# A graph network kernel on one core: the second attention's first round ahead of the last normalised tiles

### What is the reference?

```python
def _L1_gnn_ref(...):            # GRU, 3 layers
    A = (adj != 0).astype(x.dtype)
    for i in range(L):
        m = jnp.einsum('bnd,de->bne', h, weight[i])
        aggr = jnp.einsum('bst,bsd->btd', A, m)
        h = _gru_cell(aggr, h, w_ih, w_hh, b_ih, b_hh)
    return h
def _L2_gnn_ref(...):            # "the second attention"
    Wh = jnp.einsum('bnd,de->bne', h, W)
    e = leaky_relu((Wh @ a1)[:, :, None] + (Wh @ a2)[:, None, :], negative_slope=0.2)
    e = jnp.where(adj > 0, e, NEG_INF)
    alpha = jax.nn.softmax(e, axis=-1)
    return jax.nn.elu(jnp.einsum('bij,bjd->bid', alpha, Wh))
x = _layernorm(x + _L0_gnn_ref(x, adj, ...))
x = _layernorm(x + _L1_gnn_ref(x, adj, ...))     # the second normalisation
x = _layernorm(x + _L2_gnn_ref(x, adj, ...))
x = _layernorm(x + _L3_gnn_ref(x, adj, ...))
```

### What does the change do?

TensorE issues round 0 of the second attention right behind the GRU stage's last full round, ahead of the transposes of tiles 11 to 15 and the sum of tile 15. Tiles 12 and 13 are transposed at the head of round 1 and tiles 14 and 15 at the head of round 2, in the PSUM banks 2 and 3. ScalarE does its part of round 0 (two copies) behind the normalisation of tile 11, then tiles 12 and 13 are normalised, then comes round 1, then tiles 14 and 15 are normalised, then round 2. DVE no longer waits for all tiles to be normalised.

```diff
--- before.py
+++ after.py
@@ -263,9 +263,11 @@
                     body(i * 2 + h, h, lambda k: True)
             for j in range(last, n + 2):
                 body(j, j % 2, lambda k: j - k < n, lambda u: with_norm(j, u))
-            for j in range(n + 2, n + 5):
-                for u in range(2):
-                    with_norm(j, u)
+
+        def left_over(i):
+
+
+            return [NG - 4 + 2 * (i - 1) + u for u in range(2)] if i in (1, 2) else []
 
         def gru_first(body):
 
@@ -443,6 +445,14 @@
 
             def second_attention(i, live):
                 S = G2
+                for u, g in enumerate(left_over(i)):
+                    eng.wait_ge(L1["norm"], at(g))
+                    if i == 1:
+                        eng.wait_ge(L1["y"], ALL)
+                        eng.wait_ge(L1["xt"], at(NG - 5))
+                    else:
+                        eng.wait_ge(S["whev"], at(u))
+                    x_transpose(flat(X[:, g]), 2 + u).then_inc(L1["tr"], 1)
                 if live(5):
                     for u in range(2):
                         g = (i - 5) * 2 + u
@@ -460,6 +470,8 @@
                             last = mm(PS[:, u, cols(b)], TF(g)[:, cols(b)], V1[:], start=False)
                         last.then_inc(S["e"], 1)
                 if live(1):
+                    for g in left_over(i):
+                        eng.wait_ge(L1["xt"], at(g))
                     for u in range(2):
                         g = (i - 1) * 2 + u
                         eng.wait_ge(S["whev"], at(g, 2))
@@ -555,13 +567,13 @@
             pipelined(eng, PAIRS, 3, first_attention, (gru_0, gru_1))
             eng.wait_ge(G0["tev"], ALL)
             gru_pipelined(eng, gru_round, norm_step)
-
-            eng.wait_ge(L1["xt"], ALL)
-
+            eng.wait_ge(L1["xt"], at(1))
+            second_attention(0, lambda k: k <= 0)
+            norm_step(PAIRS - 1, 1, 1, lambda k: k >= 0)
             eng.wait_ge(GR["kq"], ALL)
+            eng.wait_ge(GR["t2"], at(LAYERS * NG - 1))
             mm(PS[:, 7, 0:NG], ones[:], ksum[:]).then_inc(s_ksum, 1)
-
-            for i in range(PAIRS):
+            for i in range(1, PAIRS):
                 second_attention(i, lambda k: k <= i)
 
 
@@ -721,6 +733,9 @@
 
             def second_attention(i, live):
                 S = G2
+                for u, g in enumerate(left_over(i)):
+                    eng.wait_ge(L1["tr"], at(g))
+                    copy(TF(g), PS[:, 2 + u, :]).then_inc(L1["xt"], 1)
                 if live(2):
                     eng.wait_ge(S["rden"], at(i - 2))
                     for u in range(2):
@@ -852,8 +867,23 @@
                                               bias=shift[:, h, k:k + 1], scale=rstd[:, h, k:k + 1])
                     last.then_inc(S["norm"], 1)
 
+            def second_norm(g):
+                p, h, u = g // 2, g // 2 % 2, g % 2
+                eng.wait_ge(L1["shift"], at(p))
+                for b in range(GB):
+                    k = u * GB + b
+                    last = eng.activation(X[:, g, b, :], HT[:, g, cols(b)], ACT.Identity,
+                                          bias=shift[:, h, k:k + 1], scale=rstd[:, h, k:k + 1])
+                last.then_inc(L1["norm"], 1)
+
+            second_attention(0, lambda k: k <= 0)
+            norm_step(PAIRS - 1, 1, 1, lambda k: k >= 0)
+            second_norm(NG - 3)
             eng.preload_act_table(ACT.Exp)
-            for i in range(PAIRS):
+            second_attention(1, lambda k: k <= 1)
+            for u in range(2):
+                second_norm(NG - 2 + u)
+            for i in range(2, PAIRS):
                 second_attention(i, lambda k: k <= i)
 
             def edge_weights(g, scores, weights, used):
@@ -1120,13 +1150,13 @@
             pipelined(eng, PAIRS, 3, first_attention, gru_first(gru_round))
             gru_pipelined(eng, gru_round, norm_step)
 
+            norm_step(PAIRS - 1, 1, 1, lambda k: k >= 0)
             eng.wait_ge(s_ksum, 1)
             eng.tensor_reduce(kall[:], PS[:, 7, 0:NG], AX.X, ALU.add).then_inc(s_kred, 1)
             eng.wait_ge(s_kred, 1)
 
             eng.tensor_scalar(other[:], kall[:], 0.25 * B * P * P, None, ALU.is_gt).then_inc(s_other, 1)
 
-            eng.wait_ge(L1["norm"], ALL)
             for i in range(PAIRS):
                 second_attention(i, lambda k: k <= i)
```

### What does the profiler show before the change?

How to read it: one execution, slowest core, us unless ns; L and a number is a source line. 1 busy time by engine, 2 the same in 40 slices (tenths; PEclk the granted TensorE clock), 3 DMA queues, 4 the chain that set the end, 5 groups by cost and what they waited for, 6 DMA issues and landing times.

```text
span 586.4 us, 11462 instructions
## 1 busy us (share of the span) xinstructions
PE 467.1 (80%) x3195; PEld 320.1 (55%) x3195; DVE 472.0 (80%) x1094; ACT 425.7 (73%) x990; POOL 317.7 (54%) x320
## 2 busy tenths in 40 slices
PE   1677998975689999999999899864999786665762
PEld 1555777763345555555455455433788675555651
DVE  2992999998469888888889988872269999889882
ACT  3884897883468888677667599887498888535884
POOL 1000166566266666656666567772057767756772
PEclk9977998977899999999999899975899999779885
DMA  8940000000012332233220000000000000001233
GB/s 224 296 109 1 2 1 3 1 0 0 1 37 54 61 64 54 56 66 59 54 54 18 0 2 2 1 1 1 2 1 2 1 1 1 1 0 37 73 94 89
DMA packets 62734, 22.33 MB, mean 38 GB/s; under 512 B 36576, under 2 KB 62688, under 8 KB 62688
## 3 DMA queue, kind: packets, MB, share of 16 engines
q1 hardware_dynamic: 61200, 21.05, 15.8%
q10 hardware_dynamic: 1488, 0.72, 0.5%
HBM read 9.18 MB, written 4.19 MB: 23 GB/s over the span
## 4 chain that ended last, share of the span: by engine, by line
PE 33%; DVE 31%; POOL 10%; issue 7%; ACT 6%; DVEq 1%; POOLq 0%; ACTq 0%
PE PS L331 33%; DVE X L938 7%; POOL ipow L1226 6%; DVE stats L912 5%; DVE WK L902 3%; ACT WK L851 2%; DVE WK L1061 2%; DVE mdif L902 2%; ACT TP L635 2%; DVE mdif L917 2%; POOL WK L1256 1%; POOL WK L1253 1%; DVE HT L1081 1%; DVE gmx L1012 1%; DVE stats L1113 1%
## 5 line engine op out<-in xcount | busy, mean ns | idle before, releaser
L331 PE MATMUL PS<-TP,HW 128*128 (+1 forms) x432 | 111.8, 387 | 12.2 <-DVE WK L902 11.0
L1226 POOL TENSOR_TENSOR ipow<-pvar,half 128x8 f32<-128x8 f32 x32 | 56.7, 1772 | 111.6 <-DVE pvar L902 111.5
L331 PE MATMUL PS<-WK,CW 128*128 128x512 f16 x432 | 110.9, 384 | 0.0
L635 ACT ACTIVATE WK<-PS 128x512 f32<-128x512 f32 (+1 forms) x144 | 77.7, 589 | 21.5 <-PE PS L331 16.5
L1253 POOL TENSOR_TENSOR WK<-HT,WK 128x512 f32<-128x512 f32 x48 | 61.9, 1289 | 57.9 <-ACT WK L783 54.5
L1256 POOL TENSOR_TENSOR WK<-WK 128x512 f32<-128x512 f32 x48 | 74.5, 1552 | 3.8
L1091 DVE TENSOR_TENSOR TP<-HT,TP (+1 forms) x48 | 57.7, 1203 | 20.1 <-ACT TP L635 19.0
L331 PEld LDWEIGHTS PS<-WK,CW 128*128 128x128 f16 (+1 forms) x432 | 42.9, 99 | 52.9 <-issue 3.3
L331 PEld LDWEIGHTS PS<-TP,HW 128*128 128x128 f16 x432 | 40.9, 99 | 53.9 <-issue 11.9
L804 ACT ACTIVATE WK<-PS,brz 128x512 f32<-128x512 f32 x48 | 32.8, 683 | 33.7 <-PE PS L331 33.7
L1277 POOL TENSOR_TENSOR WK<-WK 128x512 f32<-128x512 f32 x16 | 28.5, 1799 | 43.9 <-DVE WK L1054 43.9
(11 more groups left out here) (128 smaller groups left out, 1081.3 us busy)
## 6 DMA issues: line engine op xcount, KB each, us to landing
WK<-in_adj_dram SPq DMA_DIRECT2D x16, 256.0 KB, 5.3
X<-in_x_dram SPq DMA_DIRECT2D x16, 256.0 KB, 5.4
out_dram<-WK SPq DMA_DIRECT2D x16, 256.0 KB, 2.3
NP<-TP SPq DMA_TRANSPOSE x32, 3.0
NP<-in_L_gnn_w_ih_dram ACTq DMA_DIRECT2D x1, 192.0 KB, 4.4
NP<-in_L_gnn_w_hh_dram ACTq DMA_DIRECT2D x1, 192.0 KB, 6.2
NP<-in_L_gnn_weight_dram ACTq DMA_DIRECT2D x1, 192.0 KB, 7.3
NP<-in_L_gnn_W_dram ACTq DMA_DIRECT2D x2, 64.0 KB, 3.0
```

Of the source, the lines that this page charges most:

```text
L331: return eng.matmul(o, lhsT, rhs, start=start, stop=stop, skip_group_check=True)
L635: return eng.activation(o, i, ACT.Copy, scale=scale)
L1226: tt(ipow[:, h, :], pvar[:, h, :], half[:], ALU.pow).then_inc(S["pw"], 1)
```

### What were the times without the change?

| what | us |
|---|---|
| median of 3 runs | 587.95 (585.05 to 588.31) |
| the profiled execution's own time | 588.45 |
| its span in the trace | 586.4 |
| TensorE (PE) busy | 467.1 (80%) |
| VectorE (DVE) busy | 472.0 (80%) |
| ScalarE (ACT) busy | 425.7 (73%) |
| GpSimd (POOL) busy | 317.7 (54%) |

### What happened to the run time?

Faster: a run takes 0.78% less time than it did.

| | before | changed |
|---|---|---|
| median, timed side by side | 586.85 us | 581.77 us |
| lowest to highest | 585.05 to 589.0 | 581.21 to 584.54 |
| the profiled execution, and its span | 588.45, 586.4 | 583.12, 581.1 |
| TensorE, VectorE, ScalarE busy | 467.1, 472.0, 425.7 | 462.7, 473.3, 426.0 |

The ratio is 0.9922 with a 95% interval of 0.9894 to 0.995: 0.8% faster, 4.6 us of 586.85 (2.9 to 6.2). The busy times hardly moved; what moved is when the work stands.

The account below looks back on a forecast made before the run. The prediction took a handover in series as the bound: TensorE waits for ScalarE's last normalisations, then starts a 12.5 us stretch. A gain of 3 to 5.5 us, 4.2 us lasting, gave 583.7 us, range 580.8 to 586.8.

Parts of the forecast that it names:

- Round 0's scores from 395.6 to 402 us: TensorE, right behind tile 14's sum: first score tile about 4 us at half clock, second 2.4 us.
- Tile 15's sum held up by about 2.7 us: Round 0's early scores on TensorE delay tile 15's sum by about 2.7 us, and ScalarE by as much.
- The normalisations of tiles 12 and 13 and the table load end near 408 us: ScalarE ahead of round 1: normalisations of 1.6 us each and the table load, with DVE's first maxima beside them.
- Round 1 on TensorE from about 407.5 us to 416 or 418.5 us: TensorE's round 1 starts at about 407.5 us and ends at 416 or 418.5 us, depending on the clock.
- the two cases: Round 1 on TensorE: until 416 us at full clock, or 418.5 us if the clock has fallen again.
- ScalarE owes 3.3 us for tiles 14 and 15: ScalarE behind round 1: 3.3 us for tiles 14 and 15, and 0.6 us until the last is copied.
- ScalarE's round 2 at 420.3 to 422.8 us: ScalarE begins round 2 of the second attention at 420.3 to 422.8 us, against 425.87 us before.
- From there 6.7 us to ScalarE's next copies: From its start of round 2 ScalarE needs some 6.7 us to its copies, against 7.0 us before.
- 4.2 us to last to the end: Of a gain of 3 to 5.5 us, 4.2 us remain at the kernel's end, later rounds being unchanged.
- The strongest case for the other side: ScalarE waits in order for TensorE's scores at half clock throughout, eating the whole gain: 589 us; chance of slower 0.05.
- its two terms of 2 and 4 us: Scores at half clock throughout cost round 0 some 2 us more and round 1 some 4 us.

### Why was the prediction right?

The main cause of the measured gain is that round 0's scores of the second attention left the series. The change has two parts: round 0 goes ahead of the last normalised tiles, and tiles 14 and 15 are deferred, that is normalised and transposed only behind round 1. Before, TensorE waited for ScalarE to normalise the last tiles and only then made round 0's scores, 6.6 us from 410.96 to 417.60 us with a small product ahead of them; in the changed kernel they run from 396.04 us, in a stretch in which TensorE had been half idle. With the first part alone, and all four last tiles transposed ahead of round 1, the kernel took 580.99 us against 586.99 us before (ratio 0.9883, 0.9845 to 0.9922). With the deferral of tiles 14 and 15 alone, and round 0 behind the transposes of tiles 12 and 13, it took 586.28 us (ratio 0.9999, 0.9971 to 1.0027). The full change measured 581.77 us against 586.85 us, 0.9922 (0.9894 to 0.995).

The 6.6 us are not the whole sum. In the trace of the first part alone 1.9 us more come off because the transposes of the last tiles run back to back in banks of their own, and 1.7 us are lost because the early scores hold up the statistics of the last tiles; round 1's scores start 6.85 us earlier. No run has the transposes without the scores, so this split rests on the traces.

Point by point, what was forecast of the changed kernel, and what its trace has. Leads are counted from DVE's residual addition of tile 14, an instruction that all traces have (396.08 us before, 396.71 us in the changed kernel).

- Round 0's scores from 395.6 to 402 us, the first tile about 4 us at half clock, the second 2.4 us. Measured: 396.04 to about 401.8 us, 3.80 us and 1.96 us. Right to 0.4 us.
- Tile 15's sum held up by about 2.7 us. Measured: DVE's addition that waits for it started at 402.89 us against 400.13 us, and 2.1 us later when both are counted from the addition of tile 14. It cost little: with that sum ahead of the scores the kernel took 581.95 us, and round 1's scores started 0.4 us sooner.
- The normalisations of tiles 12 and 13 and the table load end near 408 us. Measured: 408.06 us (the load of 1.28 us started at 406.78 us).
- Round 1 on TensorE from about 407.5 us to 416 or 418.5 us. Measured: 407.73 to 417.92 us. Its first score tile took 3.10 us, mostly at half clock, its second 1.97 us at full clock, so it lay between the two cases.
- Behind it ScalarE owes 3.3 us for tiles 14 and 15, and 0.6 us until the last is copied. Measured: 4.42 us, from 417.15 to 421.57 us, as both tiles' copies stand behind the normalisations, with a wait of 0.27 us between them. This debt was 0.5 us too small; it began 0.8 us before TensorE ended its round.
- ScalarE's round 2 at 420.3 to 422.8 us against 425.87 us. Measured: 421.57 us. The terms named give 419.9 to 422.4 us; the forecast has 0.4 us more without saying for what, and that nearly makes up for the small debt.
- From there 6.7 us to ScalarE's next copies, 7.0 us before. Measured: 6.30 us against 6.97 us. The lead grew from 4.9 to 5.6 us; 0.51 us of that is a wait of ScalarE for TensorE at these copies, which it had before the change and no longer has.
- 4.2 us to last to the end. Measured: 4.6 us by the ratio (2.9 to 6.2), 5.1 us by the medians. This term was a little small, by the growth above. The time itself came out 1.9 us under the forecast of 583.7 us; 1.1 us of that is the kernel before, whose median was 587.95 us in the three runs that the forecast started from and 586.85 us in all seven.

What the prediction did not see is that the second part of the change brings nothing as it stands. It priced the two parts as one path, with the 3.3 us for tiles 14 and 15 behind round 1 as a debt that had to stand there. It did not have to. In the changed kernel round 1's scores start 10.5 us earlier than before, but ScalarE's round 2 only 4.9 us: 1.1 us went in round 1 itself, whose first score tile ran mostly at half clock, and 4.4 us went to tiles 14 and 15 behind it. In round 1 ScalarE had idled 3.0 us until TensorE had transposed pair 0's weights. With the two normalisations put into that wait, ScalarE's round 2 came 7.6 us earlier than before, and the kernel took 581.67 us beside 582.95 us for the changed kernel and 587.64 us for the one before. With no tile deferred it came 6.2 us earlier, again more than the 4.9 us. In the run with the deferral alone 4.70 us of lead at round 1 became 0.27 us at round 2.

The Trainium skill has a rule that bears on this deferral. "ScalarE: Activation LUTs", in its section "Table sets: the hidden batching unit", says that cheap functions such as identity are in every set. By that rule, normalising tiles 14 and 15 behind the exponentials' table load costs no second load, and the trace agrees: these activations run at 417.15 us between exponentials, with one load of 1.28 us ahead of them all and none until 483.51 us.

The strongest case for the other side was that TensorE would run both rounds at half clock throughout, for 589 us (its two terms of 2 and 4 us on top of 583.7 us give 589.7 us). It did not happen: the granted clock was 0.52 from 395 to 400 us, then 1.00, then 0.66 from 405 to 410 us, then 1.00. How much of it falls in round 1 changes from trace to trace (5.07 us for its two score tiles here, 6.45 us in a second trace of the same kernel), so this part of the forecast was also luck to about a microsecond. The clock was a cost here, but not the cause of the gain. Throw-away products in the waits of the kernel before kept the clock up; its opening stretch then took 10.05 us instead of 12.52 us and the kernel 584.97 us against 586.99 us (ratio 0.9969, 0.9938 to 1.0). The changed kernel's score rounds were no faster than those before: 10.8 us for the first two against 10.1 us.

Left open: by the timed runs, the kernels with no tile deferred, with tile 15's sum first, and with the norms in ScalarE's wait can't be told from the changed kernel with certainty, as their intervals overlap its own or touch it; the order among them rests on the traces.

### What carries over to other kernels?

At a handover between stages, look for the first work of the next stage that depends only on early tiles, and issue it in a wait of the stage before; here 6.6 us of such work left the series, and that part alone made the kernel 6.0 us faster by the medians. Deferring the last tiles of the old stage as well can be worth something only if their work lands in a wait of the engine that does it. Put behind the next round it gave back all that it had brought (4.70 us became 0.27 us). Put into the wait it kept 2.7 us more of the lead in the trace, but the timed kernel was no faster than the one that deferred nothing (0.9889 and 0.9883 of the kernel before). Follow the lead of a change from mark to mark along the chain, since a head start of 10.5 us on one engine was 4.9 us one round later on another.

### What did the runs show of the hardware?

The same pattern of waits did not always have the same effect on TensorE's clock. In the changed kernel and in the run with the deferral alone TensorE went, from round 1's products on, through the same work with the same waits of 0.9 us around the transposes of tiles 14 and 15, the clock at 1.00 until then. Then the first score tile of round 2 took 1.96 us in the one, and 3.49 us in the other, whose granted clock was 0.83 from 420 to 430 us against 1.00; from ScalarE's start of round 2 to its next copies it was 7.33 us instead of 6.30 us. Two traces of the changed kernel differ likewise: 5.07 and 6.45 us for round 1's two score tiles, which is 0.8 us at ScalarE's round 2. So here a forecast that rests on one trace's clock was off by 1.4 to 1.5 us in a pair of tiles or one tile, of which 0.8 to 1.0 us reached ScalarE.

"TensorE: Matmul & The Clock Gate" of the Trainium skill, in the part on the clock gate, says that the window in which activity is watched runs freely, so that the same kernel shows a different number of slow products from run to run. The two traces of the changed kernel agree with it: their two score tiles of round 1 took 5.07 and 6.45 us.
